# Two of four batches turned by VectorE squares and DMAs instead of TensorE, and a centred weight prepared on VectorE instead of GpSimd

### What is the reference?

```python
h = jnp.maximum(_layernorm(x, axis=-1), 0.0)            # x: 64 x 128 x 384
for l in range(2):                                      # all weights 384 x 384
    m_left = jnp.einsum('bsh,oh->bso', h, W_left[l])
    m_right = jnp.einsum('bsh,oh->bso', h, W_right[l])
    u_left = jnp.einsum('bih,bjh->bij', h, m_left) / temper
    u_right = jnp.einsum('bih,bjh->bij', h, m_right) / temper
    u = u_left * adj_tri + u_left * diag_mask + u_right * jnp.swapaxes(adj_tri, 1, 2)
    delta_exp_u = jnp.exp(u) * adj
    attention = delta_exp_u / (jnp.sum(delta_exp_u, axis=2, keepdims=True) + 1e-10)
    h_lin = jnp.einsum('bsh,oh->bso', h, W_lin[l]) + b_lin[l]
    ctx = jnp.matmul(attention, h_lin)
    h = jax.nn.relu(_layer_norm(ctx, ln_a[l], ln_b[l]))
return x + h
```

### What does the change do?

Batches 0 and 1 of x's group 1 are no longer turned by TensorE: ScalarE normalises them with the ReLU in it, VectorE turns their squares (`x_block`), 16 DMAs from SyncE and GpSimd place them, and ScalarE and VectorE split them in three pieces each. ScalarE's split of `weight(3)` (layer 1's W_left) moves ahead, and GpSimd's low part of it waits for `score_merged`. The centring of layer 1's W_lin leaves GpSimd: ScalarE adds the bias while it makes the high part, VectorE makes the low part in turn 2. The bias row is centred in turn 2 and loaded after the weights. Some VectorE work of turns 1 and 2 is reordered.

```diff
+    X_MOVED = 2
@@ SyncE
             load_raw(RAWS)
+            sp.wait_ge(x_blocked, X_MOVED)
+            for side, f in MOVES_SP:
+                sp.dma_start(x_move_out(side, f), x_move_in(side, f)).then_inc(x_moved_sp, 16)
             load_adj(1)
+            for n in range(RAWS + 1, len(WEIGHTS)):
+                sp.wait_ge(weight_lo[n - RAWS], 1)
+                load_raw(n)
             sp.dma_start(bias_row[:, 1], b_lin[1:2, :].to_broadcast([128, H])).then_inc(row_loaded, 16)
...
-            for n in range(RAWS + 1, len(WEIGHTS)):
-                sp.wait_ge(weight_lo[n - RAWS], 1)
-                load_raw(n)
@@ TensorE
             def wait_hT(t, half, b=None):
                 g = group_of(t)
-                if layer_of(t) == 0:
+                if t == 1:
+                    pe.wait_ge((xturn_hi, xturn_lo)[half], 2 * GROUP - X_MOVED)
+                    pe.wait_ge((x_moved_hi, x_moved_lo)[half], CH)
+                elif layer_of(t) == 0:
...
                     if b == 0 and n != 0 and (hs, ws) != (LO, HI):
-                        pe.wait_ge((weight_hi, weight_lo)[ws][n], 1)
+                        pe.wait_ge((weight_hi, weight_lo)[ws][n], parts(n))
...
             for k in range(BLOCKS):
                 project(0, k)
-                if 1 <= k < GROUP:
+                if X_MOVED < k < GROUP:
                     x_turn(1, k - 1)
             x_turn(1, GROUP - 1)
@@ ScalarE
                 if (layer, m) == (CENTRED, LIN):
-                    act.wait_ge(weight_centred, CH)
+                    act.wait_ge(centre_ready, 1)
+                    for c in range(CH):
+                        act.activation(w[HI][:, layer, m, c], w_raw[:, n % RAWS, c], ACT.Identity,
+                                       bias=w_neg[:, c:c + 1]).then_inc(weight_hi[n], 1)
+                    return
...
+            def x_moved_high(c):
+                act.wait_ge(x_moved_sp, 16 * len(MOVES_SP))
+                act.wait_ge(x_moved_pool, 16 * len(MOVES_POOL))
+                act.activation(columns(hT[1][HI][:, c, 0:X_MOVED * S], X_MOVED),
+                               moved(hT_full[:, c, 0:X_MOVED * S], X_MOVED), ACT.Copy).then_inc(x_moved_hi, 1)
...
             project(0, 1)
-            x_turn(1, 0)
             project(0, 2)
             x_square_root(1, 2, 4)
-            x_turn(1, 1)
             x_normalise(2)
...
             linear(0, 2)
+            weight(3)
             project(0, 5)
             linear(0, 3)
             x_turn(1, 3)
+            for c in range(CH):
+                x_moved_high(c)
             act.wait_ge(vec_loaded, VECS)
-            weight(3)
             touch_exp()
...
                 linear(t, 2)
+                linear(t, 3)
                 if t == 1:
                     weight(len(WEIGHTS) - 1)
-                linear(t, 3)
@@ VectorE
+            def centred_weight_low(n):
+                layer, m = WEIGHTS[n]
+                for c in range(CH):
+                    dve.wait_ge(weight_hi[n], c + 1)
+                    dve.scalar_tensor_tensor(out=w[LO][:, layer, m, c], in0=w_raw[:, n % RAWS, c],
+                                             scalar=w_neg[:, c:c + 1], in1=w[HI][:, layer, m, c].bitcast(f32),
+                                             op0=ALU.add, op1=ALU.subtract).then_inc(weight_lo[n], 1)
...
+            def x_block(b):
+
+                dve.wait_ge(x_normed, GROUP + b + 1)
+                dve.transpose(z_blocks[:, :, b, :], z[1][:, b, :].rearrange("p (j q) -> p j q", q=SQUARE)
+                              ).then_inc(x_blocked, 1)
+
+            def x_moved_low(c):
+                dve.wait_ge(x_moved_hi, c + 1)
+                own = slice(0, X_MOVED * S)
+                dve.tensor_tensor(columns(hT[1][LO][:, c, own], X_MOVED), moved(hT_full[:, c, own], X_MOVED),
+                                  columns(hT[1][HI][:, c, own].bitcast(f32), X_MOVED),
+                                  ALU.subtract).then_inc(x_moved_lo, 1)
...
             project(0, 0)
+            for b in range(X_MOVED):
+                x_block(b)
             weight_low(2)
             project(0, 1)
-            x_turn(1, 0)
             x_statistics(1, 2)
...
             x_shift_of(2, 4, GROUP + 2)
-            x_turn(1, 1)
             project(0, 2)
...
             x_turn(1, 3)
             linear_low(0, 3)
+            for c in range(CH):
+                x_moved_low(c)
             dve.wait_ge(vec_loaded, VECS)
             score_mask(0, 0)
...
                 if t == 1:
-                    bias_centre()
+                    weight_statistics(len(WEIGHTS) - 1, 0, 2)
                 else:
                     project(t, 0)
-                project(t, early)
...
+                if t > 1:
+                    project(t, 2)
                 for b in (2, 3, 0, 1):
                     z_block(t - 1, b)
-                for k in range(early + 2, BLOCKS):
+                if t > 1:
+                    bias_centre()
+                    centred_weight_low(len(WEIGHTS) - 1)
+                for k in range(3, BLOCKS):
                     project(t, k)
@@ GpSimd
-            def centre_weight(n):
-                pool.wait_ge(centre_ready, 1)
-                for c in range(CH):
-                    pool.tensor_scalar(w_raw[:, n % RAWS, c], w_raw[:, n % RAWS, c], w_neg[:, c:c + 1], None,
-                                       ALU.add).then_inc(weight_centred, 1)
...
             first_linear_weight(2)
+            pool.wait_ge(x_blocked, X_MOVED)
+            for side, f in MOVES_POOL:
+                pool.dma_start(x_move_out(side, f), x_move_in(side, f)).then_inc(x_moved_pool, 16)
+            pool.wait_ge(score_merged, 1)
             weight_low(RAWS)
             weight_low(RAWS + 1)
             for t in range(LAST - 1):
                 context_std(t, 0, GROUP)
                 z_moves(t)
-                if t == 0:
-                    centre_weight(len(WEIGHTS) - 1)
-                    weight_low(len(WEIGHTS) - 1)
```

More of the change, by code:

```diff
@@ L156, in context_bank, with moved, columns @@
             return bank[:, LAST_CONTEXT[b] if t == LAST else 3 + b]
[L158 to L164, removed]
+        def moved(b_in_run, batches=GROUP):
+            return b_in_run.rearrange("p (s b q) -> p s b q", s=SIDES, b=batches)
+        def columns(by_batch, batches=GROUP):
+            return by_batch.rearrange("p (b s q) -> p s b q", b=batches, s=SIDES)
         def x_turn_bank(g, b):
@@ L225, in adj_gnn_kernel @@
         centre_ready = sem("centre_ready")
-        weight_centred = sem("weight_centred")
         bias_stats = sem("bias_stats")
@@ L234, in adj_gnn_kernel @@
         ctx_normed_dve = sem("ctx_normed_dve")
+        x_blocked = sem("x_blocked")
+        x_moved_sp = sem("x_moved_sp")
+        x_moved_pool = sem("x_moved_pool")
+        x_moved_hi = sem("x_moved_hi")
+        x_moved_lo = sem("x_moved_lo")
         z_blocked = sem("z_blocked")
@@ L251, in adj_gnn_kernel, with parts, turned @@
         block = ctx.enter_context(nc.Block())
+        def parts(n):
+            return CH if WEIGHTS[n] == (CENTRED, LIN) else 1
+        def turned(g, b):
+            return GROUP * g + b + 1 - (X_MOVED if g else 0)
         VECS = 16 * 2
@@ L268, in move_in, with x_move_out, x_move_in @@
             return z_blocks[side * SQUARE:(side + 1) * SQUARE].rearrange(
+                "p (c f) b q -> p f c (b q)", c=CH)[:, f]
+        def x_move_out(side, f):
+            wide = X_MOVED * SQUARE
+            return hT_full[f * SQUARE:(f + 1) * SQUARE, :, side * wide:(side + 1) * wide]
+        def x_move_in(side, f):
+            return z_blocks[side * SQUARE:(side + 1) * SQUARE, :, 0:X_MOVED, :].rearrange(
                 "p (c f) b q -> p f c (b q)", c=CH)[:, f]
@@ L322, in _ @@
                     sp.wait_ge(zturn_lo, CH * g)
+                else:
+                    sp.wait_ge(x_moved_lo, CH)
                 for side, f in MOVES_SP:
@@ L346, in x_turn @@
                 if g:
-                    pe.wait_ge(xturn_lo, GROUP + b if b else 1)
+                    pe.wait_ge(xturn_lo, GROUP + b - X_MOVED if b > X_MOVED else 1)
                 for c in range(CH):
@@ L645, in first_linear_weight @@
                 act.activation(w[HI][:, 0, LIN, c], w_raw[:, 0, c], ACT.Copy).then_inc(lin0_hi[c], 1)
+            def x_moved_high(c):
[3 more added lines that the diff above has]
+                               moved(hT_full[:, c, 0:X_MOVED * S], X_MOVED), ACT.Copy).then_inc(x_moved_hi, 1)
             def x_turn(g, b):
-                act.wait_ge(xturn_mm, GROUP * g + b + 1)
+                act.wait_ge(xturn_mm, turned(g, b))
                 act.activation(hT[g][HI][:, :, b * S:(b + 1) * S],
@@ L678, in x_normalise @@
                 act.wait_ge(x_shifted, b // 2 + 1)
-                act.activation(z[1][:, b, :], x_in[1][:, b, :], ACT.Identity, bias=x_shift[:, b:b + 1],
```

(42 more changed lines are left out.)

### What does the profiler show before the change?

How to read it: one execution, slowest core, us unless ns; L and a number is a source line. 1 busy time by engine, 2 the same in 40 slices (tenths; PEclk the granted TensorE clock), 3 DMA queues, 4 the chain that set the end, 5 groups by cost and what they waited for, 6 DMA issues and landing times.

```text
span 120.2 us, 1894 instructions; the slowest of 8 cores (119.4 to 120.2 us)
## 1 busy us (share of the span) xinstructions
PE 111.6 (93%) x651; PEld 100.7 (84%) x651; DVE 96.5 (80%) x227; ACT 61.5 (51%) x130; POOL 33.9 (28%) x53
## 2 busy tenths in 40 slices
PE   6988999999999999999999999999999999999900
PEld 6877988878988888999977788999989999999700
DVE  0667588999776999989698979867699999688791
ACT  4143449495946414425996017319976214643640
POOL 6045000000260623299508030760001300023070
PEclk9999999999999999999999999999999999999985
DMA  3899987999960000064000000360000030300303
GB/s 100 157 248 305 310 146 137 250 155 105 179 220 9 5 0 0 0 140 122 3 0 5 0 0 0 74 172 16 5 3 0 0 131 0 136 0 0 131 3 131
DMA packets 10777, 10.21 MB, mean 85 GB/s; under 512 B 1808, under 2 KB 10512, under 8 KB 10768
## 3 DMA queue, kind: packets, MB, share of 16 engines
q1 hardware_dynamic: 9968, 9.12, 31.6%
q0 software_dynamic: 512, 0.79, 2.7%
q10 hardware_dynamic: 288, 0.20, 0.5%
HBM read 6.95 MB, written 1.57 MB: 71 GB/s over the span
## 4 chain that ended last, share of the span: by engine, by line
PE 57%; DVE 16%; ACT 7%; DMA 7%; SPq 5%; issue 4%; POOL 2%; DVEq 0%; ACTq 0%
PE bank L373 28%; PE bank L440 12%; PE bank L498 9%; DMA x_in<-in_x_dram 5%; PE bank L568 4%; SPq L324 4%; DVE h_lin L956 3%; PE bank L448 2%; PE bank L350 2%; ACT hT_full L691 2%; DMA hT_full<-z_blocks 2%; DVE z_blocks L933 2%; DVE c_bn L1011 2%; DVE nT L945 2%; ACT hT L685 1%
## 5 line engine op out<-in xcount | busy, mean ns | idle before, releaser
L373 PE MATMUL bank<-hT,w 128*128 128x512 f32 (+1 forms) x270 | 53.3, 351 | 0.0
L373 PEld LDWEIGHTS bank<-hT,w 128*128 128x128 f32 x270 | 43.2, 188 | 7.0 <-DVE hT L939 0.6
L697 ACT ACTIVATE nT<-bank 128x512 fp32r<-128x512 f32 (+1 forms) x30 | 15.1, 510 | 17.1 <-PE bank L373 17.0
L440 PE MATMUL bank<-w,hT 128*128 128x384 f32 x117 | 22.1, 337 | 0.0
L440 PEld LDWEIGHTS bank<-w,hT 128*128 128x128 f32 x117 | 20.0, 188 | 0.4 <-ACT hT L649 0.2
L498 PE MATMUL bank<-nT,hT 128*128 128x256 f32 x144 | 18.7, 284 | 0.0
L945 DVE TENSOR_TENSOR nT<-bank,nT 128x512 fp32r<-128x512 f32 (+1 forms) x30 | 16.8, 573 | 1.9 <-ACT nT L697 1.5
L498 PEld LDWEIGHTS bank<-nT,hT 128*128 128x128 f32 x144 | 18.1, 191 | 0.2 <-DVE nT L945 0.2
L1329 POOL TENSOR_TENSOR w<-w_raw,w 128x1152 fp32r<-128x1152 f32 x3 | 8.1, 2700 | 30.3 <-ACT w L641 30.3
L703 ACT ACTIVATE h_lin<-lin_full 128x384 fp32r<-128x384 f32 x15 | 7.6, 520 | 10.6 <-DVE lin_full L951 10.6
L956 DVE TENSOR_TENSOR h_lin<-lin_full,h_lin 128x384 fp32r<-128x384 f32 x15 | 10.4, 699 | 1.6 <-ACT h_lin L703 1.5
(11 more groups left out here) (87 smaller groups left out, 126.2 us busy)
## 6 DMA issues: line engine op xcount, KB each, us to landing
x_in<-in_x_dram SPq DMA_DIRECT2D x8, 192.0 KB, 7.7
w_raw<-in_L_gnn_W_left_dram SPq DMA_DIRECT2D x2, 576.0 KB, 8.2
w_raw<-in_L_gnn_W_right_dram SPq DMA_DIRECT2D x2, 576.0 KB, 11.3
out_dram<-z SPq DMA_DIRECT2D x3, 384.0 KB, 2.7
hT_full<-z_blocks SPq DMA_DIRECT2D x16, 48.0 KB, 2.2
hT_full<-z_blocks POOLq DMA_DIRECT2D x16, 48.0 KB, 2.1
w_raw<-_L_gnn_W_lin_turned_dram SPq DMA_DIRECT2D x3, 192.0 KB, 5.7
w_raw<-_L_gnn_W_lin_turned_dram SPq DMA_DIRECT2D x1, 576.0 KB, 14.8
```

Of the source, the lines that this page charges most:

```text
L373: mm = pe.matmul(project_bank(k, first, end), w[ws][:, layer, m, o, c * 128:(c + 1) * 128], hT[g][hs][:, o, first * S:end * S], start=(ope ...
L440: mm = pe.matmul(linear_bank(t, b)[:, 0:H], hT[g][hs][:, c, b * S:(b + 1) * S], w[ws][:, layer, LIN, c, :], start=(i == 0 and not own_bias ...
L697: act.activation(nT[HI][:, c, first:end, m, :], project_bank(k, first, end).rearrange("p (b i) -> p b i", i=S), ACT.Copy).then_inc(project ...
```

### What were the times without the change?

| | before |
|---|---|
| time, median of 3 runs | 121.65 us (121.55 to 121.65) |
| profiled execution: its own time | 121.95 us |
| profiled execution: span of the slowest core | 120.2 us |
| TensorE (PE) busy | 111.6 us, 93% of the span |
| VectorE (DVE) / ScalarE (ACT) / GpSimd (POOL) busy | 96.5 / 61.5 / 33.9 us |
| low part of one turned batch, DVE L919 (128 x 384), mean | 553 ns |
| low part of one whole weight, POOL L1329 (128 x 1152), mean | 2700 ns |

### What was predicted before the run?

The prediction took TensorE, busy 93% of the span, as the bound almost everywhere. It summed 0.45 + 1.45 - 0.40 = 1.5 us, forecast plus 1.25 because some may be hidden, and predicted 122.9 us, range 121.5 to 123.9.

### Did it help?

Slower: a run takes 0.64% more time than it did.

The changed kernel takes 122.26 us (median of 16 runs, 122.02 to 123.62) against 121.66 us before (16 runs on the same chip): a ratio of 1.0064, 95% interval 1.0042 to 1.0087. It is slower by about 0.6 us by the medians, and by 0.5 to 1.1 us by the interval.

What follows compares the result with a forecast made beforehand.

Steps and rivals of the forecast that it cites:

- Two turns less on TensorE, 0.66 us: Turn 0: two turns of 0.33 us leave TensorE, 0.66 us in all, if no new waits arise.
- The squares make batch 2 late, a net loss of 0.45 us: Turn 0: VectorE's squares delay batches 2 and 3's statistics about 0.5 us; TensorE runs on about 0.45 us later than before.
- TensorE waits 1.45 us for the low part of layer 1's W_left in turn 1: Turn 1's projections: GpSimd's low part, held for the score mask, ends near 37.4 us; TensorE wants it at 35.95 us.
- TensorE began turn 1's projections at 34.09 and wanted it after two passes: Turn 1, before the change: after two passes of 0.7 us, TensorE wanted W_left's low part at 35.5 us.
- three moved low parts, 1.2 us: VectorE, ahead of the first score mask: three moved low parts, estimated 0.4 us each; the mask ends near 34.7 us.
- W_lin's split leaves GpSimd, 0.40 us gained: Turn 1's end: without GpSimd's split, the 0.40 us TensorE waited because of a blocked VectorE goes away.

### Why was the prediction half right?

The change was forecast to cost 1.25 us; it cost 0.60 us (122.26 us against 121.66 us). The direction and the range held, but partly by luck: the largest term of the forecast, a wait of 1.45 us, did not exist, and the largest net loss, 0.61 us in turn 3, was not seen. Without the wait that did not exist, the forecast's own sum is 0.45 - 0.40 = 0.05 us, no change to speak of.

- **Two turns less on TensorE, 0.66 us.** Right as a saving that is there to be had: with the order on VectorE mended, the stretch from turn 0's first projection to the first score fell from 13.88 us to 13.18 us.
- **The squares make batch 2 late, a net loss of 0.45 us.** Right: TensorE waited 0.90 us before batch 2's turn, and the stretch grew from 13.88 to 14.32 us, by 0.44 us. The cause is the order on VectorE, where two batches' squares stood ahead of the statistics that batch 2's normalising needs: with the statistics ahead of the squares, and nothing else changed, the kernel took 121.24 us, 1.02 us less. With the turns put back on TensorE the stretch was again 13.89 us, though the kernel still took 122.25 us: 0.35 us went into a pause of GpSimd between the two semaphore instructions that close the program (0.43 us apart instead of 0.08), which is no work of the turns and whose cause is open.
- **TensorE waits 1.45 us for the low part of layer 1's W_left in turn 1.** Wrong. The step that failed is "TensorE began turn 1's projections at 34.09 and wanted it after two passes": turn 1 is layer 0 on the second group and uses layer 0's weights. GpSimd ended that low part at 36.24 us, and its first user, turn 2's first projection, started at 59.56 us. GpSimd's wait for the score mask cost TensorE nothing. The path to it was mis-sized too. The forecast put three moved low parts, 1.2 us, in front of the mask and had it end near 34.7 us; its own terms give 33.27 + 0.43 + 1.2 = 34.9 us. Measured from turn 0's first projection, the mask started 0.46 us later than before (17.92 against 17.46 us, mean over the cores), about TensorE's own delay of 0.44 us: the three low parts, 1.09 us together, went mostly where VectorE had stood idle for 0.90 us before the mask.
- **W_lin's split leaves GpSimd, 0.40 us gained.** Right in kind, too small: the stretch from turn 2's first projection to its first linear fell from 15.63 to 14.99 us, by 0.64 us, in all six traces of kernels with that work moved. VectorE's last low part of `h_lin` in turn 1, once 2.74 us long while GpSimd worked, is back at 0.5 us, and the gain lies where TensorE had waited for it: from the start of the contexts that needed it to the start of the next projection TensorE took 1.72 us before the change and 1.07 us after (slowest cores). No run moved this part alone.
- **Not seen: the bias row's low part at the head of turn 3.** Before the change it stood at the end of turn 1. It is 0.56 us on VectorE, now ahead of the low part that frees the first projection's bank, and it stretched the way from turn 3's first projection to its first linear from 8.63 to 9.24 us. This is the largest net loss and a main cause of the result: with this one operation moved to where VectorE is idle, the kernel took 121.75 us, 0.51 us less, as fast as before the change within its interval.
- **Not seen: 0.19 us in turn 1**, between its first linear and turn 2's first projection (10.80 to 10.99 us). VectorE there has three low parts of projections behind the squares where it had two, and the last of them ends 2.55 us after the first linear began instead of 2.37 us. That is read from the traces; it was not tried alone.

So the kernel is slower because two pieces of VectorE work stand ahead of what TensorE needs next, 0.61 us in turn 3 and 0.44 us net in turn 0 (the two turns saved there included), and 0.25 us come from turns 1 and 2, against 0.64 us gained at turn 1's end. With both pieces moved out of the way it took 120.75 us, 0.7% below the kernel before (ratio 0.993, 0.9902 to 0.9958).

### What carries over to other kernels?

When work moves to an engine that is off the critical path, ask of each place where it lands what stands right behind it in that engine's queue, and who waits for that: 0.56 us of bias work cost TensorE 0.61 us ahead of a bank's release and nothing in a gap of 0.86 us. Before pricing a wait, look up which turn first uses the result; a semaphore that comes late costs only if its reader is there. Two profiled executions can differ by half a microsecond before the changed code starts, so compare stretches between the same operations, core by core, and not the spans. In two of the variants tried this also found 0.35 us behind the last store, where no engine had work of the kernel left.

### What did the hardware show unexpectedly?

While GpSimd made a weight's low part (33.57 to 36.24 us), VectorE's product of two SBUF tiles (`em_full`) took 2.09 us instead of its median 0.416 us and ended at 36.51 us, just after GpSimd; the score product that reads PSUM and one SBUF tile (`u_sum`) ran in its usual 0.42 us in the kernel before, at 33.73 us, in the middle of GpSimd's low part (32.16 to 34.90 us). The kernel before shows the long case in turn 1, where a low part of `h_lin`, from two SBUF tiles, took 2.74 us and ended at 66.34 us, GpSimd at 65.93 us. The Trainium skill, SBUF — State Buffer, section "SBUF: two separate sides", calls the port pair that the two engines share "an exclusive lock, not a bandwidth split", held for the whole instruction by whichever starts first, against VectorE operations with two SBUF inputs when GpSimd's operation reads SBUF. The trace agrees: GpSimd started 0.85 us ahead, and `em_full` took 2.09 us against 0.42 us. In the changed kernel this block costs TensorE nothing, since the contexts that need the exponents start only at 38.06 us; at the end of turn 1 before the change the same block made TensorE wait.

The time from the last store's issue to the end of the span was 2.77 to 2.87 us in five of the programs and 3.17 and 3.31 us in two (the changed kernel with all turns put back on TensorE, without and with the bias row's low part later), with stores that land equally fast. The difference is one pause: GpSimd's two closing semaphore instructions start 0.08 us apart in the five and 0.43 to 0.45 us apart in the two, on every core. In the two, and in none of the five, a transfer of 8192 bytes on an instruction queue starts behind that close, 1.1 to 1.4 us after the first of the two instructions; whether the two belong together, no run tried. The pause was enough to hide most of a gain of 0.43 us, and its cause stays open.
